# Softmax maximum and sums: folding over the partitions by VectorE's block transposes

### What does this kernel compute?

```python
xn = layernorm(x)                            # x: (2, 2048, 512) f32
q, k = xn @ Wq.T, xn @ Wk.T                  # rank 64
attn = softmax(q @ k.T, axis=-1)             # over 2048 keys; the same scores for all 16 heads
out = (attn @ (xn @ Wv.T)) @ Wo.T
g = silu(down(silu(gate(xn)) * up(xn)))      # hidden 2048
x + out * g
```

### What was edited?

`turn_max` and `spread_max` go from TensorE, VectorE and ScalarE; VectorE's `find_max` takes the place of `turn_max` in the table. `over_partitions` transposes the tile in blocks of 32 x 32, reduces along the free axis, copies the four partition groups side by side and reduces again. For the maximum the result is copied to all four groups and transposed back from a broadcast source. The matmuls for the sums go too: `invert_sums` folds `p_sum` the same way on VectorE, before the `vo_lo` subtractions, and takes the reciprocal.

```diff
--- before.py
+++ after.py
@@ -42,6 +42,7 @@
 
 WV, WO = range(2)
 NEWTON_STEPS = 3
+QUAD, QUADS = 32, 4
 WARM_UP = 9
 GATE, UP, DOWN = range(3)
 
@@ -71,8 +72,7 @@
 put("keys", [3], (4, GATE))
 put("own", [0], (1, GATE))
 put("scores", range(TILES), (5, GATE), (5, UP), (5, DOWN), (6, GATE), (6, UP), (6, DOWN), (7, GATE), (7, UP))
-put("turn_max", [0], (7, DOWN))
-put("spread_max", [0], (8, GATE))
+put("find_max", [0], (7, DOWN))
 put("shift", range(TILES), (8, UP), (9, GATE), (9, UP), (10, GATE), (11, GATE), (12, GATE), (13, GATE), (14, GATE))
 put("norm", range(TT, TILES), (4, DOWN), (6, DOWN), (7, UP), (8, UP), (8, DOWN), (9, DOWN), (10, DOWN), (12, UP),
     (13, DOWN), (14, UP), (14, DOWN), (15, GATE))
@@ -164,13 +164,15 @@
         wk_centred = sb("wk_centred", [P, KD, RANK], F32, wk_place)
         wk_place.close()
         run_max = sb("run_max", [P, N], F32)
-        max_col = sb("max_col", [P, TT], F32)
+        quarter = sb("quarter", [P, QUADS * TT], F32)
+        quarters = sb("quarters", [QUAD, QUADS, QUADS * TT], F32)
+        whole_row = sb("whole_row", [P, QUADS * TT], F32)
 
         before_max = ExitStack()
         k_low = sb("k_low", [RANK, N], F32, before_max)
         k_sum = sb("k_sum", [RANK, N], F32, before_max)
         before_max.close()
-        max_wide = sb("max_wide", [P, TT, P], F32)
+        turned = sb("turned", [P, N], F32)
         max_row = sb("max_row", [P, N], F32)
         rinv = sb("rinv", [P, TT], F32)
         stats = sb("stats", [P, TILES, 6], F32)
@@ -213,13 +215,12 @@
         silu_done, mul_done, gated_hi_ready, gated_lo_ready = (
             sem("silu_done"), sem("mul_done"), sem("gated_hi_ready"), sem("gated_lo_ready"))
         s_done, s_copied, s_maxed = sem("s_done"), sem("s_copied"), sem("s_maxed")
-        max_turned, max_found, max_spread, max_ready = (
-            sem("max_turned"), sem("max_found"), sem("max_spread"), sem("max_ready"))
+        folding, max_ready = sem("folding"), sem("max_ready")
         shifted, exp_done, p_hi_ready, p_lo_ready, summed = (
             sem("shifted"), sem("exp_done"), sem("p_hi_ready"), sem("p_lo_ready"), sem("summed"))
         ax_done, ax_hi, ax_lo = sem("ax_done"), sem("ax_hi"), sem("ax_lo")
         g_ready, vo_hi_ready, vo_lo_ready = sem("g_ready"), sem("vo_hi_ready"), sem("vo_lo_ready")
-        sums_done, rinv_ready = sem("sums_done"), sem("rinv_ready")
+        rinv_ready = sem("rinv_ready")
         att_done, gated_att = sem("att_done"), sem("gated_att")
         out_ready, out_stored = sem("out_ready"), sem("out_stored")
 
@@ -404,24 +405,7 @@
                               start=(h == HI), stop=(h == LO))
                 last.then_inc(s_done, 1)
 
-            def turn_max(_):
-
-                pe.wait_ge(s_maxed, TILES)
-                pe.wait_ge(s_copied, TILES)
-                for t in range(TT):
-                    last = nc.tensor.transpose(ps[:, B_SIDE, t * P:(t + 1) * P], run_max[:, t * P:(t + 1) * P],
-                                               ident[:])
-                last.then_inc(max_turned, 1)
-
-            def spread_max(_):
-
-                pe.wait_ge(max_found, 2)
-                for t in range(TT):
-                    last = mm(ps[:, B_SIDE + 1, t * P:(t + 1) * P], max_wide[:, t, :], ident[:], start=True, stop=True)
-                last.then_inc(max_spread, 1)
-
-            stages = {"keys": make_keys, "own": make_own, "scores": scores, "turn_max": turn_max,
-                      "spread_max": spread_max}
+            stages = {"keys": make_keys, "own": make_own, "scores": scores}
 
             def one_beside(at, step):
 
@@ -502,7 +486,7 @@
 
             pe.wait_ge(silu_done, HC)
             pe.wait_ge(mul_done, HC)
-            pe.wait_ge(max_ready, 1)
+            pe.wait_ge(s_copied, TILES)
             LAST = TILES - TT
             for j in range(LAST):
                 if j == 1:
@@ -517,21 +501,13 @@
                 for j in range(LAST, TILES):
                     last = attend(j, k)
                 last.then_inc(ax_done, 1)
-                if k == 2:
-
-                    pe.wait_ge(summed, TILES)
-                    pe.wait_ge(g_ready, TT)
-                    for t in range(TT):
-                        last = mm(ps[:, TT - 1, t:t + 1], p_sum[:, t * P:(t + 1) * P], ones_square[:, 0:1],
-                                  start=True, stop=True)
-                    last.then_inc(sums_done, 1)
 
             def attention_out(t, k, cols=slice(0, DIM), bank=None):
                 return triple(ps[:, t if bank is None else bank, cols], lambda a: ax[a][:, k, t * P:(t + 1) * P],
                               lambda b: vo[b][:, k, cols], k == 0, k == KD - 1)
 
             pe.wait_ge(vo_lo_ready, KD)
-            pe.wait_ge(rinv_ready, 1)
+            pe.wait_ge(g_ready, TT)
             for t in range(2):
                 for k in range(KD - 1):
                     pe.wait_ge(ax_lo, k + 1)
@@ -602,10 +578,6 @@
                     nc.scalar.activation(p_whole[:, j, :], ps[:, B_SIDE + j % 2, :], ACT.Copy,
                                          scale=rstd[:, j:j + 1]).then_inc(s_copied, 1)
 
-            def spread_max(_):
-                act.wait_ge(max_spread, 1)
-                copy(max_row[:], ps[:, B_SIDE + 1, :]).then_inc(max_ready, 1)
-
             def exponentials(j):
                 act.wait_ge(shifted, j + 1)
                 nc.scalar.activation(p_whole[:, j, :], p_whole[:, j, :], ACT.Exp).then_inc(exp_done, 1)
@@ -619,7 +591,7 @@
                 copy(xn_hi[:, j, :], xn_whole[:, j, :]).then_inc(xn_hi_ready, 1)
 
             stages = {"load_x": load_x, "split_x": split_x, "keys": make_keys, "own": make_own, "scores": scores,
-                      "spread_max": spread_max, "exp": exponentials, "split_p": split_p, "split_xn": split_xn}
+                      "exp": exponentials, "split_p": split_p, "split_xn": split_xn}
 
             def split_wvo(j):
                 act.wait_ge(wvo_loaded[j], 16)
@@ -769,13 +741,43 @@
                     nc.vector.tensor_tensor(run_max[:], p_whole[:, j, :], run_max[:], ALU.max
                                             ).then_inc(s_maxed, 1)
 
-            def turn_max(_):
-                dve.wait_ge(max_turned, 1)
-                nc.vector.reduce_max(max_col[:], ps[:, B_SIDE, :].rearrange("p (t j) -> p t j", t=TT), AX.X
-                                     ).then_inc(max_found, 1)
-                dve.wait_ge(max_found, 1)
-                nc.vector.tensor_copy(max_wide[:], max_col[:].unsqueeze(2).broadcast_to([P, TT, P])
-                                      ).then_inc(max_found, 1)
+            folds = [0]
+
+            def fold_step(ins):
+
+                folds[0] += 1
+                ins.then_inc(folding, 1)
+
+            def over_partitions(src, op):
+
+                nc.vector.transpose(turned[:], src[:]).then_inc(folding, 1)
+                folds[0] += 1
+                dve.wait_ge(folding, folds[0])
+                fold_step(nc.vector.tensor_reduce(quarter[:], turned[:].rearrange("p (b i) -> p b i", i=QUAD), AX.X, op))
+                dve.wait_ge(folding, folds[0])
+                for q in range(QUADS):
+                    fold_step(nc.vector.tensor_copy(quarters[:, q, :], quarter[q * QUAD:(q + 1) * QUAD, :]))
+                dve.wait_ge(folding, folds[0])
+                fold_step(nc.vector.tensor_reduce(whole_row[0:QUAD, :], quarters[:].rearrange("p q b -> p b q"), AX.X, op))
+                dve.wait_ge(folding, folds[0])
+
+            def find_max(_):
+                dve.wait_ge(s_maxed, TILES)
+                over_partitions(run_max, ALU.max)
+                for q in range(1, QUADS):
+                    fold_step(nc.vector.tensor_copy(whole_row[q * QUAD:(q + 1) * QUAD, :], whole_row[0:QUAD, :]))
+                dve.wait_ge(folding, folds[0])
+                nc.vector.transpose(max_row[:].rearrange("p (b i) -> p b i", i=QUAD),
+                                    whole_row[:].unsqueeze(2).broadcast_to([P, QUADS * TT, QUAD])).then_inc(max_ready, 1)
+
+            def invert_sums():
+                dve.wait_ge(summed, TILES)
+                over_partitions(p_sum, ALU.add)
+                fold_step(nc.vector.reciprocal(whole_row[0:QUAD, :], whole_row[0:QUAD, :]))
+                dve.wait_ge(folding, folds[0])
+                by_quad = whole_row[0:QUAD, :].rearrange("p (t q) -> p q t", q=QUADS)
+                for q in range(QUADS):
+                    nc.vector.tensor_copy(rinv[q * QUAD:(q + 1) * QUAD, :], by_quad[:, q, :]).then_inc(rinv_ready, 1)
 
             def shift(j):
 
@@ -800,7 +802,7 @@
                 rest(xn_lo[:, j, :], xn_whole[:, j, :], xn_hi[:, j, :]).then_inc(xn_lo_ready, 1)
 
             stages = {"stats": statistics, "guess": lambda n: guess(n, BLOCKS), "norm": normalize, "split_x": split_x,
-                      "keys": make_keys, "own": make_own, "scores": scores, "turn_max": turn_max, "shift": shift,
```

(7 more changed lines are left out.)

### What did one profiled run look like?

How to read it: one execution, slowest core, us unless ns; L and a number is a source line. 1 busy time by engine, 2 the same in 40 slices (tenths; PEclk the granted TensorE clock), 3 DMA queues, 4 the chain that set the end, 5 groups by cost and what they waited for, 6 DMA issues and landing times.

```text
span 237.0 us, 3415 instructions; the slowest of 8 cores (233.8 to 237.0 us)
## 1 busy us (share of the span) xinstructions
PE 225.1 (95%) x1006; PEld 184.6 (78%) x1006; DVE 155.5 (66%) x274; ACT 113.5 (48%) x196; POOL 11.8 (5%) x25
## 2 busy tenths in 40 slices
PE   7697999989999999999999999899999999999994
PEld 6576788767888878888888888678888888888884
DVE  0678887469787577775778854699920799902245
ACT  2243646365734747553353539647314999402100
POOL 1561000000002200000000000000000000000000
PEclk9799999999999999999999999999999999999999
DMA  5999469869141332404134325403100910000013
GB/s 137 280 311 358 186 213 318 159 182 243 57 133 48 89 95 39 119 17 131 44 92 133 65 76 127 129 7 137 44 0 8 297 52 0 1 3 0 0 44 133
DMA packets 9617, 26.68 MB, mean 113 GB/s; under 512 B 896, under 2 KB 1152, under 8 KB 8960
## 3 DMA queue, kind: packets, MB, share of 16 engines
q1 hardware_dynamic: 9312, 24.38, 35.8%
q10 hardware_dynamic: 288, 2.10, 2.7%
HBM read 24.38 MB, written 2.10 MB: 112 GB/s over the span
## 4 chain that ended last, share of the span: by engine, by line
PE 64%; DMA 12%; DVE 10%; ACT 5%; issue 5%; SPq 1%; DVEq 0%; ACTq 0%
PE ps L335 40%; PE ps L499 18%; DMA gu_whole<-wgu 4%; DMA xr_whole<-xt 4%; DMA xn_whole<-x 4%; PE ps L403 2%; PE ps L385 2%; DVE gated_whole L844 1%; DVE gu_lo L681 1%; DVE xr_lo L681 1%; DVE down_lo L681 1%; ACT gu_hi L554 1%; DVE xn_whole L735 1%; ACT p_whole L611 1%; DVE stats L702 1%
## 5 line engine op out<-in xcount | busy, mean ns | idle before, releaser
L335 PE MATMUL ps<-xt_own,gu_hi 128*128 128x512 f32 x256 | 79.2, 391 | 2.2 <-DVE gu_lo L681 1.2
L335 PEld LDWEIGHTS ps<-xt_own,gu_hi 128*128 128x128 f32 x256 | 47.7, 188 | 13.2 <-issue 3.4
L335 PE MATMUL ps<-xt_own,gu_lo 128*128 128x512 f32 x128 | 49.8, 389 | 0.0
L681 DVE TENSOR_TENSOR gu_lo<-gu_whole,gu_hi 128x512 fp32r<-128x512 f32 x32 | 21.7, 687 | 12.3 <-ACT gu_hi L554 12.3
L554 ACT ACTIVATE gated_hi<-gated_whole 128x512 fp32r<-128x512 f32 x16 | 10.1, 633 | 40.5 <-DVE gated_whole L844 40.5
L335 PEld LDWEIGHTS ps<-xt_own,gu_lo 128*128 128x128 f32 x128 | 24.0, 188 | 5.1
L335 PE MATMUL ps<-down_hi,gated_hi 128*128 128x512 f32 x64 | 25.2, 393 | 0.8 <-DVE gated_lo L681 0.8
L554 ACT ACTIVATE gu_hi<-gu_whole 128x512 fp32r<-128x512 f32 x32 | 19.0, 624 | 12.7 <-DMA gu_whole<-wgu 12.7
L499 PE MATMUL ps<-p_hi,xn_hi 128*128 128x512 f32 x64 | 25.0, 391 | 0.0
L335 PE MATMUL ps<-down_lo,gated_hi 128*128 128x512 f32 x64 | 24.9, 390 | 0.0
L499 PE MATMUL ps<-p_hi,xn_lo 128*128 128x512 f32 x64 | 24.9, 389 | 0.0
(11 more groups left out here) (109 smaller groups left out, 329.9 us busy)
## 6 DMA issues: line engine op xcount, KB each, us to landing
gu_whole<-wgu SPq DMA_DIRECT2D x16, 512.0 KB, 5.2
down_whole<-wdown SPq DMA_DIRECT2D x16, 256.0 KB, 2.8
xn_whole<-x SPq DMA_DIRECT2D x3, 1024.0 KB, 9.2
xr_whole<-xt ACTq DMA_DIRECT2D x2, 1024.0 KB, 7.1
fold_whole<-wvo SPq DMA_DIRECT2D x3, 512.0 KB, 9.3
xn_whole<-x SPq DMA_DIRECT2D x4, 256.0 KB, 7.8
xr_whole<-xt SPq DMA_DIRECT2D x1, 1024.0 KB, 16.3
fold_scratch<-fold_out SPq DMA_DIRECT2D x1, 1024.0 KB, 4.1
```

The costliest lines, as they stand in the source:

```text
L335: ins = mm(dst, stat(a), mov(b), start=(first and i == 0), stop=(last and i == 2))
L681: return nc.vector.tensor_tensor(dst, whole, first.bitcast(F32), ALU.subtract)
```

### What were the times without the change?

| | us |
|---|---|
| median of 3 runs | 239.82 (239.67 to 254.73) |
| the profiled execution: its own time | 239.06 |
| its span, slowest core (core 6) | 237.0 |
| spans of all cores | 233.8 to 237.0 |
| TensorE matmuls busy | 225.1 (95%) |
| VectorE busy | 155.5 (66%) |
| ScalarE busy | 113.5 (48%) |
| GpSimd busy | 11.8 (5%) |

### What happened to the run time?

Run time went down by 1.1%.

| | before | after |
|---|---|---|
| median time, us | 239.75 | 236.70 |
| span of the slowest core in the profiled execution, us | 237.0 | 234.6 |
| TensorE matmuls busy, us | 225.1 | 223.1 |
| VectorE busy, us | 155.5 | 160.0 |
| ScalarE busy, us | 113.5 | 113.0 |

The ratio of the times is 0.9893, with a 95% interval of 0.9847 to 0.9939: 1.07% faster, somewhere between 0.6% and 1.5%. Times in this document are medians of all runs, and each ratio leaves out the runs in which the cores of one die ran slower, here one of the kernel before (254.73 us).

A forecast was written before the change was run, and what follows sets the result against it. The prediction took TensorE to bound the kernel where the change acts. Turning 0.44, spreading 0.89 and column sums 0.79 us, together 2.12 us, leave it: 239.8 - 2.1 = 237.7 us, range 236.7 to 239.2.

The forecast's parts named there:

- The main cause: TensorE bounds the kernel; turning the maximum (0.44 us), spreading it (0.89 us) and column sums (0.79 us) leave it, together 2.12 us.
- VectorE's work: On VectorE, the fold of the maximum takes about 4 us with hand-overs, the sums about 3.5 us before vo_lo; nothing stalls.
- The sums: In the attention's chain of waits, the column sums leaving TensorE save 0.79 us.
- The maximum: At 110 us, TensorE starts 1.33 us earlier without turning and spreading, and this is carried to the end.
- That leaves about 1.2 us, so nothing stalls: Behind the fold, gated_lo ends at 112.1 us; matmuls on it begin at 113.3 us; called the tight place.
- The way to the other side: Block transposes cost four times 0.68 us, find_max takes 8 us, gated_lo is 3 us late; time about 240.5 us.
- matmuls without a gap from 104 us almost to the end: On TensorE, matmuls follow one another without a gap from 104 us; VectorE and ScalarE only prepare operands beside them.

### Why was the prediction right?

The forecast was 237.7 us, 2.1 us or 0.9% less, within 236.7 to 239.2 us. Measured were 236.70 us against 239.75 us before, exactly at the low end of that range; the ratio gives 1.07% less (0.6% to 1.5%).

**The main cause was named rightly and is shown.** The kernel is bound by TensorE's stream of matmuls, and three small pieces of work left that stream: four transposes that turned the running maximum, four products that spread it, and four products for the column sums. With the maximum alone moved to VectorE, the stretch of TensorE around it took 8.38 us and no longer 9.56 us. With the sums alone moved, the attention stretch took 46.24 us and no longer 47.19 us. With all three pieces issued twice in the kernel before, the same stretches took 10.86 and 48.09 us. The two changes together gave 1.06 + 0.95 = 2.01 us in the stages, beside the 2.12 us of the prediction.

**VectorE's work is off the path, nearly.** The prediction put the block transpose of 128x512 fp32 at 0.68 us and the fold of the maximum at about 4 us; measured were 0.71 us and 4.2 us. VectorE's busy time grew by 4.5 us and the kernel got faster, because that time ran beside matmuls and held them up by 0.34 us only.

**The sums were sized too low.** They were taken at the 0.79 us that the chain of waits gave them; freed were 0.95 us. The twelve matmuls behind them had taken 2.89 us where twelve take 2.72 us undisturbed. That isn't special to the fp32 products: twelve matmuls behind a short wait took 2.84 us.

**The maximum was sized too high, by a wrong step.** The prediction counted 1.33 us for turning and spreading; 1.06 us were kept (two neighbouring stretches took 9.56 + 8.16 us before, 8.38 + 8.28 us after). Freed were 1.40 us, since the first stretch takes 8.16 us with neither the pieces nor a wait in it, and 0.34 us were given back: 0.22 us as a wait and 0.12 us in the matmuls behind it. The step that failed is "That leaves about 1.2 us, so nothing stalls". VectorE was forecast well there, but the step held the time at which TensorE gets to the matmuls that need `gated_lo` (a low part that VectorE computes behind the fold), 113.3 us, fixed from the trace before. The gain itself moves that time forward: with the pieces gone TensorE arrives 1.3 to 1.4 us earlier, which uses up the margin. The trace after shows it: `gated_lo` ended at 111.14 us, and the matmul behind it started at 111.40 us, 0.45 us behind the one before it where 0.23 us is usual. With the fold put behind `gated_lo` that stretch fell to the full 8.16 us, and the next grew to 8.59 us, as another operand from VectorE, `gated_whole`, was then late.

So the close match of 2.12 and 2.01 us is in part luck: one term was 0.27 us too large, another 0.16 us too small.

**The way to the other side was real.** The prediction said that a much slower fold would make `gated_lo` late and TensorE wait. With the fold done twice, 2.8 us more on VectorE, TensorE waited 3.2 us there, and the kernel was 1.1% slower than before. The prediction priced a fold 4 us longer at 3 us of waiting, again with the old margin; measured, what VectorE took longer was waited for in full (the added fold took 3.2 us, the stretch grew by 3.15 us). On six of eight cores the granted clock fell behind the wait as well and cost another 1.6 to 2.8 us, which the prediction had not counted. VectorE's share of 68% said nothing of that: at this place it had no room.

**TensorE was not quite gapless.** The prediction had matmuls without a gap from 104 us almost to the end. On the slowest core before, TensorE waited 0.97 us at 150 us for `gu_lo`, a low part of the weights that VectorE makes, and 0.45 us at 156 us for `gated_lo`; after, 1.37 and 0.44 us. The chain of waits passes there through a weight load, issued at 132.8 us as TensorE had finished a chunk, and through work of ScalarE and VectorE behind it, so an earlier start can pass through as well. The stretch with these waits took 17.5 to 17.9 us (medians) in the four kernels that fold the maximum once on VectorE, and 17.0 to 17.1 us in the three that leave it on TensorE. So some of the gain may be lost there; with 16.3 to 18.7 us on single cores that isn't shown.

**How much beyond the stages?** The first medians differ by 3.05 us, the stages by 2.0 us. The first interval reaches from 1.5 to 3.7 us, and a second timing of the same kernel gave 0.90% or 2.2 us. The mean span of the eight cores fell by 1.9 us in that timing (standard error 0.5), by 1.8 us with the fold moved (0.2), and by 1.1 us with the maximum alone (0.2). That leaves no sign of a further gain. That the rest of the 3.05 us is the spread of the slowest core, whose stretches at the loads of x and around 150 us vary by over a microsecond in both kernels, is likely, not shown.

### What carries over to other kernels?

In a kernel whose chain of waits is one engine's stream, a small piece of work in that stream is worth its own time and a little more, and moving it elsewhere can pay even if it takes longer there: here 2.0 us came back for 4.5 us more on VectorE. When checking whether the other engine delivers in time, move the deadline forward by the gain first; a margin read from the trace before is too large by just that much. And compare stages, not only totals: here they showed 0.2 us where the spans of the eight cores scattered by 3 us.

### What did the runs show of the hardware?

- A block transpose on VectorE (128x512 fp32, 32 x 32 blocks) costs 0.71 us, also from a source that is broadcast along the free axis (0.71 us), about what the reduction of the same tile costs (0.69 us). Four copies of 32x16 take 0.75 us together. So a fold over the partitions down to one row of 512 values cost 2.8 us on VectorE (106.39 to 109.19 us). The Trainium skill says in "VectorE: DVE Perf Modes", rules for kernel authors, that a reduction along the partition axis isn't possible on VectorE; no single instruction did it here, but the sequence of transpose, reduction, copies and reduction did.
- An fp32 product of 128x128 in TensorE's stream cost 0.22 us (0.89 us for four, with two records each), as much as an fp32r product of four times the columns at its spacing of 0.23 us. The first matmuls behind a break in the stream are slower: twelve took 2.89 us behind the sums and 2.84 us behind a wait, and not 2.72 us.
- Behind one wait of 3.2 us the granted clock fell to about half (0.51) on some cores and stayed at 1.00 on others of the same execution. On the six cores that slowed down, the next stretch took 1.6 to 2.8 us longer.
- Block transposes on VectorE left TensorE's matmuls at their spacing of 0.23 us, both beside the fold of the maximum behind `gated_lo` and beside that of the sums (180 matmuls in 40.80 us).
